# The encoder's reciprocal deviation in PSUM instead of SBUF

## The edit

The reciprocal deviation loses its own SBUF tile and is written to PSUM bank 7, over the variance from which it was computed. The product on VectorE then reads one operand from PSUM and one from SBUF. Since the bank is in use until the product has read it, the next variance matmul waits for the semaphore of the product instead of that of the exponential. The three tiles behind the old one move down by 512 columns.

```diff
-        R_COLS = 2 * 8 * 128 * 2 + 2 * BATCH + 10 * GROUP
+        R_COLS = 2 * 8 * 128 * 2 + 2 * BATCH + 9 * GROUP
...
-        lnv, rsd, yn, d1, d2 = (carve(GROUP) for _ in range(5))
+        lnv, yn, d1, d2 = (carve(GROUP) for _ in range(4))
...
-        lg, gap = PS[:, 1, :], PS[:, 7, :]
+        lg, gap, rsd = PS[:, 1, :], PS[:, 7, :], PS[:, 7, :]
...
                 if not (isinstance(before[1], int) and before[1] < 1):
-                    pe.wait_ge(sd_ready[before[0]], before[1])
+                    pe.wait_ge(yn_ready[before[0]], before[1])
                 nc.tensor.matmul(PS[:, 7, :], Vm[:], sqd[layer], start=True, stop=True).then_inc(v_ready[layer], 1)
```

## The program it belongs to

```python
def layer_norm(x, g, b):
    mu = jnp.mean(x, axis=-1, keepdims=True)
    var = jnp.mean((x - mu) ** 2, axis=-1, keepdims=True)
    return (x - mu) * jax.lax.rsqrt(var + EPS) * g + b
x = hood_coords / RADIUS                     # 3 values for each edge
d = jax.nn.gelu(layer_norm(x @ Wd1 + bd1, g1, b1), approximate=False)
d = jax.nn.gelu(layer_norm(d @ Wd2 + bd2, g2, b2), approximate=False)
```

## Baseline

| | before |
|---|---|
| median of 3 runs | 4259.57 us (4254.6 to 4260.45) |
| profiled execution | 4257.52 us, its span 4255.7 us |
| busy, share of the span | PE 76%, PEld 56%, DVE 73%, ACT 45%, POOL 67% |
| first pass, 150 to 1010 us | PE 671, DVE 585, ACT 616, POOL 647 us busy of 860 |
| second pass, 1020 to 2100 us | PE 838, DVE 795, ACT 674, POOL 767 us busy of 1080 |
| granted TensorE clock | 0.88 in the first pass, 0.66 in the second |

### Its profile

One profiled execution on the slowest core, in us unless ns is written; L12 is line 12 of the kernel. 1 busy time (PEld: TensorE's weight loads), 2 busy tenths in 40 slices (PEclk: granted clock), 3 DMA queues, 4 the chain that ended last, 5 costly groups with the idle time before them and its releaser, 6 DMA issues. The chain is left out here.

```text
span 4255.7 us, 80759 instructions
## 1 busy us (share of the span) xinstructions
PE 3228.7 (76%) x23698; PEld 2376.3 (56%) x23698; DVE 3092.3 (73%) x7770; ACT 1897.5 (45%) x2386; POOL 2862.1 (67%) x2975
## 2 busy tenths in 40 slices
PE   0577777777777877878696999999867777777772
PEld 0455555554444544544396888788745555555551
DVE  8666666665777777777745888787638888888886
ACT  0477777776666666666560111111123333333331
POOL 5577777774777777777301777777667777777773
PEclk9988898888676576576598999999958888898886
DMA  3333333332222222222100333333326666666662
GB/s 70 85 96 100 97 99 100 100 99 74 63 64 64 64 65 64 66 64 64 40 1 19 87 86 88 86 87 87 77 76 187 183 191 181 189 186 187 186 184 81
DMA packets 416410, 424.58 MB, mean 100 GB/s; under 512 B 234790, under 2 KB 311382, under 8 KB 416228
## 3 DMA queue, kind: packets, MB, share of 16 engines
q0 software_dynamic: 95344, 172.96, 17.5%
q1 hardware_dynamic: 251648, 121.98, 10.7%
q10 hardware_dynamic: 69364, 128.95, 8.3%
HBM read 258.87 MB, written 164.74 MB: 100 GB/s over the span
## 5 line engine op out<-in xcount | busy, mean ns | idle before, releaser
L767 POOL DMA_INDIRECT Rg<-table,idx x2058 | 1989.1, 967 | 976.7 <-issue 952.2
L924 PE MATMUL PS<-Rg 128*64 128x40 f32 x6272 | 486.3, 266 | 174.1 <-DMA Rg<-table,idx 95.1
L924 PEld LDWEIGHTS PS<-Rg 128*64 128x64 f32 x6272 | 463.2, 177 | 229.4 <-issue 229.4
L767 POOL DMA_INDIRECT Z<-table128a,idx x392 | 369.9, 944 | 148.6 <-issue 139.3
L858 PE MATMUL PS<-rows,Z 125*128 125x192 bf16 x4900 | 431.0, 249 | 36.3 <-DVE Z L2026 36.3
L767 POOL DMA_INDIRECT Z<-table,idx x392 | 369.9, 944 | 119.5 <-issue 108.5
L858 PEld LDWEIGHTS PS<-rows,Z 125*128 125x128 bf16 x4900 | 407.9, 99 | 57.9 <-issue 56.8
L2026 DVE TENSOR_SCALAR Z<-Z,nidc 125x512 bf16<-125x512 f16 x1225 | 377.5, 377 | 0.9 <-DMA Z<-src_of_pe_chunks 0.9
L882 PE MATMUL PS<-Rg,hot_p 128*125 128x300 bf16 x784 | 235.4, 420 | 161.3 <-DVE Rg L1680 159.2
L1696 DVE TENSOR_TENSOR_SCAN Rg<-keep,Rg,PS 64x1024 f32<-64x1024 uint8 x98 | 229.2, 2339 | 151.4 <-PE PS L844 147.1
L934 PEld LDWEIGHTS PS<-Z 125*128 125x128 bf16 x2450 | 226.9, 103 | 188.9 <-issue 185.5
(11 more groups left out here) (319 smaller groups left out, 6438.3 us busy)
## 6 DMA issues: line engine op xcount, KB each, us to landing
states<-Z ACTq DMA_DIRECT2D x98, 768.0 KB
Rg<-table,idx POOLq DMA_INDIRECT x2058
w_at_starts<-acc SPq DMA_DIRECT2D x49, 512.0 KB
encoded_attr<-Rg ACTq DMA_DIRECT2D x98, 256.0 KB
states<-Rg ACTq DMA_DIRECT2D x98, 256.0 KB
Z<-w_at_starts SPq DMA_DIRECT2D x196, 128.0 KB
Z<-encoded_attr SPq DMA_DIRECT2D x98, 256.0 KB
keep<-keep_flags SPq DMA_DIRECT2D x98, 128.0 KB
```

The source lines that it names most:

```text
L767: nc.gpsimd.indirect_dma_start(ring[:, s, to, 0:w], None, table, bass.IndirectOffsetOnAxis(idx[:, s, k:k + 1], 0)).then_inc(gathered[kd][s ...
L924: last = nc.tensor.matmul(PS[half, s, 0:WB], rows_k, hotd[:, s, q, k, :], start=(k == 0), stop=(k == 7), skip_group_check=True)
```

## A guess before measuring

No engine was taken as full; TensorE and VectorE alternate in the edge passes. Adding 11 ns and taking off 28 ns saves 17 ns, times 196 about 3 us, counted as 1 us: 4258 us, range 4247 to 4269 us.

## Measured

Run time went down by 0.51%.

| | before | after |
|---|---|---|
| median | 4254.6 us (7 runs) | 4233.78 us (7 runs) |
| ratio | | 0.9949, 95% interval 0.9936 to 0.9963 |
| profiled execution, its span | 4257.52 us, 4255.7 us | 4235.01 us, 4233.2 us |
| busy, PE / DVE / ACT / POOL | 3228.7 / 3092.3 / 1897.5 / 2862.1 us | 3266.0 / 3094.9 / 1895.2 / 2835.9 us |

The kernel became 21 us faster. I had forecast no measurable change, 4258 us, in a range whose lower end is 4247 us, and had given a faster kernel a chance of 0.17. The busy times tell where to look: VectorE's and ScalarE's hardly moved, TensorE's rose by 37 us at a slightly lower granted clock (0.821 against 0.830), and GpSimd's fell by 26 us, on an engine that the change does not touch.

A forecast was written before the change was run, and what follows sets the result against it.

The forecast's parts named there:

- The product costs 11 ns more.: VectorE's product in the edge encoder: with one PSUM operand it takes 692 ns instead of 681 ns, adding about 11 ns.
- The exponential costs 28 ns less.: ScalarE's exponential in the edge encoder: writing PSUM, it gets about 28 ns shorter; similar ones took 602 against 629 ns.
- The later wait is free.: Next variance matmul on TensorE: waiting for the product costs nothing, with 3.8 us of slack in the turn shown.
- The 14 us: Slower case, late exponentials: one half turn of ten short by 0.69 us, 20 times, ending at 4273 us; slower chance 0.14.
- No engine is full.: Two edge-window passes: no engine is full; in the second, TensorE 838 us and VectorE 795 us of 1080, alternating.
- the sum: Both edge passes: 11 ns added and 28 ns taken off give 17 ns, times 196 about 3 us, counted as 1 us.
- some twenty: Edge passes: the product is one of some twenty instructions VectorE takes in order in each half turn, 196 times.

## Afterwards

### Why the forecast of no change was wrong

**The cause.** Before the change, VectorE's product of the centred rows and the reciprocal deviation read both operands from SBUF, and a gather of GpSimd (an indirect DMA that fetches 128 node rows) that began while it ran took 1183 ns on average (113 of them) instead of 944 ns. That is 27 us of GpSimd's time, and GpSimd's gathers set the pace of both passes, so most of it was on the clock. With one operand from PSUM such gathers took 943 ns, and the kernel went from 4254.6 to 4233.78 us (ratio 0.9949). With only the product's read moved to PSUM the ratio was 0.9939 (0.9923 to 0.9956); with only the exponential's write moved there it was 0.9999 (0.9989 to 1.0008). With a second product added to the changed kernel, the time was 4231.8 us where that product read PSUM and 4250.86 us where it read two SBUF tiles.

**"The product costs 11 ns more."** I took 692 ns from another product with a PSUM operand, against 681 ns. Measured: 674 ns, so the sign was wrong as well as the size. It was of no effect: a whole second product of 672 ns in every half turn left the time at 4231.8 us.

**"The exponential costs 28 ns less."** Measured: 601 instead of 630 ns. This was right, but worth nothing that shows: with this write moved and the product still reading SBUF the kernel took 4254.76 us against 4253.48 us before.

**"The later wait is free."** The variance matmul now waits for the product instead of the exponential. It holds: the kernel of 4254.76 us has this wait too. The 14 us that I had priced for turns in which the exponential comes late did not come.

**"No engine is full."** This step failed. I read busy shares, 838 us of TensorE and 795 us of VectorE in 1080 us, and concluded that the two alternate; GpSimd's 767 us stood beside them in the table, and I did not take it up. The gathers' group says otherwise: in 930 us of the second pass 702.0 us busy and 228.8 us idle, of which 225.2 us is "issue", 0.30 us ahead of each gather, and only 3.7 us a wait for another engine. A stream with a fixed gap and next to no releasers can set the pace. VectorE in the same stretch had 72 us of idle time ahead of its window adds, and TensorE waited 52 us for gathers to land ahead of its window sums. That the gathers do set it is what a second product, added to the changed kernel, shows: reading PSUM, its 132 us of VectorE's work cost nothing; reading two SBUF tiles, it held 80 gathers for 19 us in all, and the kernel took 19 us more.

**What the sum left out.** This is the step by which the forecast was wrong. I priced the product's operand only by the product's own duration, and the whole change at 1 us. Its effect on a neighbour had no term, so it stood at nothing; it was worth 27 us of GpSimd's time and about 21 us of the kernel's. The trace before already held it: mean gather 974 ns against a median of 944 ns, with single ones of up to 1,618 ns, which a work of one fixed size does not explain by itself. The Trainium skill states a mechanism ("SBUF — State Buffer", Who interferes with whom): a VectorE instruction with two SBUF inputs contends with a GpSimd instruction that reads SBUF, since its second input comes through a read interface that the two engines share. The traces agree that the two engines contend: gathers took 1175 to 1184 ns on average beside two SBUF operands, 943 or 944 ns beside one. That what is held up is the gather's reading of its index tile in SBUF fits, and was not tested by itself.

The same page of the Trainium skill ("SBUF — State Buffer", SBUF: two separate sides) says that whichever of the two starts first has the port for its whole instruction and the other blocks fully. The traces agree where the product was first: in the kernel before, 93 gathers began in the first 0.45 us of a product, and 91 of them took longer than 944 ns by what the product still had to run, less 0.12 to 0.14 us (the other two, begun 0.01 us into it, took 944 ns); one begun 0.28 us into a product of 0.68 us took 1.21 us, and in the kernel with only the write moved one begun 0.07 us into it took 1.42 us. They do not agree where the gather was first: the 127 products that began while a gather was under way took 676 ns on average, none over 706 ns, where the other 69 took 686 ns. Three gathers that had begun 0.1 us before a product took 1.60 to 1.62 us, so a gather can be held just after its own start, too. A count does not change this account, but it was off: VectorE takes 26 instructions in a half turn of the second pass (2,335 in 90 half turns), not some twenty.

**The starting point.** The 4258 us were counted from 4259.57 us, the median of 3 runs. With four more runs the median before is 4254.6 us, so about 5 us of the distance between 4258 and 4233.78 us come from the starting point, and the rest from the missing term.

### What to carry to other kernels

Before a share of busy time is trusted, add the busy and idle time of each engine's main group in the stretch: if the sum is the stretch and next to no idle time has a releaser, that engine is the first to suspect of setting the pace, at any busy share; here it did so at 75%. Then add work to another engine, which shows whether it does. Where this engine is GpSimd and its work is gathers, look at the operands of VectorE's two-input instructions that run beside it: here, moving one operand to PSUM removed the stall although VectorE gained nothing. The sign to look for was a mean above the median on an instruction of one fixed size, 974 ns against 944 ns.

### What the runs showed beyond the question

VectorE had room to spare: 196 more products of about 0.67 us, 132 us of work, changed the time from 4233.78 to 4231.8 us, within the spread of the runs. And in the second pass (1070 to 2000 us) the granted TensorE clock was lower after the change, 0.61 against 0.66, with TensorE busy for 789 instead of 726 us of 930, while the passes became shorter: TensorE did the same work more slowly and still did not hold the kernel up.
